# Exp and weighted scores kept in the scores' PSUM banks: a two-layer graph kernel on eight cores

**Profile.** One profiled execution on the slowest core, in us unless ns is written; L12 is line 12 of the kernel. 1 busy time (PEld: TensorE's weight loads), 2 busy tenths in 40 slices (PEclk: granted clock), 3 DMA queues, 4 the chain that ended last, 5 costly groups with the idle time before them and its releaser, 6 DMA issues.

```text
span 89.4 us, 1168 instructions; the slowest of 8 cores (85.8 to 89.4 us)
## 1 busy us (share of the span) xinstructions
PE 76.4 (85%) x417; PEld 66.5 (74%) x417; DVE 63.3 (71%) x151; ACT 30.8 (34%) x59; POOL 24.5 (27%) x26
## 2 busy tenths in 40 slices
PE   5929409999999947899999759999999999999970
PEld 5718307988988726699999457899988987889960
DVE  0012588583778999994689999999698876196480
ACT  5000202526594770630014818870004416023400
POOL 3000040009419997000009980000014000032600
PEclk9999965589999999555999999999999999999999
DMA  0789999997999994000000000000000000000436
GB/s 9 171 217 186 237 307 323 153 66 111 290 342 304 168 309 166 0 0 0 0 0 0 0 7 0 4 0 0 0 0 0 0 7 0 0 0 0 160 110 200
DMA packets 6397, 8.59 MB, mean 96 GB/s; under 512 B 364, under 2 KB 4088, under 8 KB 6392
## 3 DMA queue, kind: packets, MB, share of 16 engines
q1 hardware_dynamic: 6392, 8.53, 38.3%
HBM read 7.48 MB, written 1.05 MB: 95 GB/s over the span
## 4 chain that ended last, share of the span: by engine, by line
PE 38%; issue 27%; POOL 16%; DMA 8%; DVE 5%; SPq 2%; POOLq 0%
PE ps L619 35%; DMA x_in<-x 8%; POOL adj_in L233 7%; POOL x_in L224 5%; POOL rstd L221 4%; PE ps L626 2%; DVE xn L412 2%; DVE nmr L406 1%; DVE st L382 1%; DVE x L609 1%; SPq L188 1%; SPq L185 1%; SPq L184 0%; SPq L186 0%; PE ps L747 0%
## 5 line engine op out<-in xcount | busy, mean ns | idle before, releaser
L221 POOL TENSOR_TENSOR rstd<-ve,neg_half 128x4 f32<-128x4 f32 x4 | 4.6, 1138 | 42.5 <-DVE ve L395 42.5
L233 POOL TENSOR_TENSOR adj_in<-adj_in,mask_all 128x512 f32<-128x512 f32 x8 | 11.5, 1461 | 0.0
L619 PE MATMUL ps<-vh,Ph 128*128 128x258 f32 x32 | 10.0, 334 | 0.4 <-ACT Ph L296 0.4
L619 PE MATMUL ps<-vl,Ph 128*128 128x258 f32 x32 | 9.6, 323 | 0.0
L448 DVE TENSOR_TENSOR Pm<-E,adjT_in 128x512 f32<-128x512 f32 x8 | 8.4, 1080 | 0.7 <-ACT E L292 0.7
L619 PEld LDWEIGHTS ps<-vh,Ph 128*128 128x128 f32 x32 | 7.3, 228 | 0.9 <-ACT Ph L296 0.7
L452 DVE TENSOR_TENSOR Pl<-Pm,Ph 128x512 fp32r<-128x512 f32 x8 | 7.6, 963 | 0.3
L296 ACT ACTIVATE Ph<-Pm 128x512 fp32r<-128x512 f32 x8 | 5.0, 632 | 7.7 <-DVE Pm L448 7.6
L619 PEld LDWEIGHTS ps<-vl,Ph 128*128 128x128 f32 x32 | 7.5, 233 | 0.1
L619 PE MATMUL ps<-wqkT_sb 128*128 128x256 f32 x8 | 3.9, 641 | 3.5 <-DMA wqkT_sb<-wqkT 3.5
L238 POOL TENSOR_TENSOR x<-sv,x 128x256 f32<-128x256 f32 x4 | 2.9, 732 | 14.0 <-ACT sv L314 13.9
(11 more groups left out here) (135 smaller groups left out, 198.2 us busy)
## 6 DMA issues: line engine op xcount, KB each, us to landing
adjT_in<-adjT SPq DMA_DIRECT2D x2, 1024.0 KB, 16.1
adj_in<-adj SPq DMA_DIRECT2D x2, 1024.0 KB, 17.7
wqkT_sb<-wqkT SPq DMA_DIRECT2D x1, 512.0 KB, 9.2
x_in<-x SPq DMA_DIRECT2D x1, 512.0 KB, 10.8
mask_all<-nodemask SPq DMA_DIRECT2D x2, 256.0 KB, 16.2
out<-x SPq DMA_DIRECT2D x2, 256.0 KB, 2.7
out<-x SPq DMA_DIRECT2D x4, 128.0 KB, 2.1
wk_sb<-wk SPq DMA_DIRECT2D x1, 256.0 KB, 3.3
```

Source lines behind the costliest of these rows:

```text
L221: nc.gpsimd.tensor_tensor(rstd[:], ve[:], neg_half[:], ALU.pow).then_inc(rstd_sem, 1)
L233: nc.gpsimd.tensor_tensor(adj_t, adj_t, mask_all[n.number][:], ALU.mult).then_inc(adjm_ready, 1)
L619: mm = nc.tensor.matmul(out_ap, stationary, moving, start=begins and i == 0, stop=ends and i == len(pairs) - 1)
```

**Timings so far.**

- time, median of 3 runs: 89.18 us (88.78 to 89.28)
- profiled execution, slowest core (core 0): 89.4 us
- spans of all cores: 85.8 to 89.4 us
- core 0 / core 4 / core 7: span: 89.4 / 88.3 / 87.8 us
- core 0 / core 4 / core 7: mean granted TensorE clock: 0.924 / 0.996 / 0.961
- core 4: TensorE waits for hTl (L417) / for Ph (L296): 1.7 / 0.8 us
- core 0: PE / DVE / ACT / POOL busy: 85% / 71% / 34% / 27%

**Reference program.**

```python
h = relu(layernorm(x))
query = h @ Wq.T + bq;  keyt = h @ Wk.T + bk;  value = h @ Wv.T + bv
weight = adj * exp(query @ keyt.T)                    # 512 x 512
x = x + (weight / weight.sum(2)) @ value              # layer 0
h = relu(layernorm(x))
q, k = split(h @ Wqk)
w = (1/16) * mask * sum(q * (adj @ (k * mask)), -1)
x = x + softmax(w, axis=1)[:, :, None] * (h @ Wv1)    # layer 1
```

**Change tried.**

`exp_scores` writes its result back into the tile's PSUM bank, `weigh` multiplies there in place, and `P_high` and `P_low` read from there; E and Pm in SBUF are gone. The score banks are thus held until `P_low` has read them. The banks of the projections, the weighted values and layer 1 are dealt anew, and four waits of TensorE change with them: it no longer waits for the exps ahead of `project_s(second)`, `weighted_values(first)` and `project_s2(first)`, it waits for `sTl` of the second graph ahead of its values, and for all four residuals of the first graph only ahead of the second graph's scores, where it waited for one ahead of each tile of values.

```diff
@@ -72,20 +58,23 @@
         ps = ctx.enter_context(nc.psum_tensor("ps", [P, 8, 512], F32))
         BANK_WARM, BANK_ROWS, BANK_BIAS, BANK_M0, BANK_M1 = 5, 6, 4, 2, 7
         BANK_TR = 0
-        BANK_SPROJ = 2
-        BANK_S2PROJ = (2, 6)
+        BANK_SPROJ = (2, 6)
+        BANK_S2PROJ = (6, 2)
         BANK_V = (4, 5, 6, 7)
         BANK_S = (2, 3, 4, 5)
-        BANK_PV = ((4, 5, 6, 7), (0, 1, 6, 7))
-        BANK_S2 = ((4, 5, 2, 3), (5, 2, 0, 6))
-        BANK_V2 = ((4, 1, 7, 6), (5, 2, 4, 0))
-        BANK_SMALL = 3
+        BANK_PV = (0, 1, 2, 3)
+        BANK_S2 = ((4, 5, 6, 7), (5, 6, 0, 2))
+        BANK_V2 = ((4, 1, 3, 2), (5, 6, 4, 0))
+        BANK_SMALL = 7
         m1_psum_rows = ps[:, BANK_M1, :].rearrange("p (k d) -> p k d", k=KD)
 
         def small(n, col, width):
             at = n.number * 256 + col
             return ps[:, BANK_SMALL, at:at + width]
         MAX_COL, SUM_COL = P, P + 8
+
+        def score_bank(t):
+            return ps[:, BANK_S[t]]
 
         def v2_tile(n, t):
             return ps[:, BANK_V2[n.number][t], 0:D]
@@ -119,7 +108,6 @@
         s2Th, s2Tl = sb("s2Th", [P, KD, N], F32R), sb("s2Tl", [P, KD, N], F32R)
         vh, vl = sb("vh", [P, T, VC], F32R), sb("vl", [P, T, VC], F32R)
         e_row = sb("e_row", [P, T])
-        E, Pm = sb("E", [P, T, N]), sb("Pm", [P, T, N])
         Ph, Pl = sb("Ph", [P, T, N], F32R), sb("Pl", [P, T, N], F32R)
         row_inv = sb("row_inv", [P, T])
         st1, st2 = sb("st1", [P, T, 6]), sb("st2", [P, T, 6])
@@ -278,7 +266,7 @@
 
             def sT_high(n, k):
                 act.wait_ge(sT_psum, n.count(KD, k + 1))
-                nc.scalar.activation(sTh[:, k], ps[:, BANK_SPROJ + k], ACT.Identity, bias=sbias[:, k:k + 1]
+                nc.scalar.activation(sTh[:, k], ps[:, BANK_SPROJ[n.number] + k], ACT.Identity, bias=sbias[:, k:k + 1]
                                      ).then_inc(sTh_ready, 1)
 
             def v_high(n, pair):
@@ -289,11 +277,11 @@
             def exp_scores(n, t):
                 act.wait_ge(s_psum, n.count(T, t + 1))
                 act.wait_ge(e_ready, n.count(2, t // 2 + 1))
-                nc.scalar.activation(E[:, t], ps[:, BANK_S[t]], ACT.Exp, bias=e_row[:, t:t + 1]).then_inc(exp_ready, 1)
+                nc.scalar.activation(score_bank(t), score_bank(t), ACT.Exp, bias=e_row[:, t:t + 1]).then_inc(exp_ready, 1)
 
             def P_high(n, t):
                 act.wait_ge(p_ready, n.count(T, t + 1))
-                nc.scalar.activation(Ph[:, t], Pm[:, t], ACT.Identity).then_inc(ph_ready, 1)
+                nc.scalar.activation(Ph[:, t], score_bank(t), ACT.Identity).then_inc(ph_ready, 1)
 
             def h2T_high(n, k):
                 act.wait_ge(h2T_psum, n.count(KD, k + 1))
@@ -425,7 +413,7 @@
 
             def sT_low(n, k):
                 dve.wait_ge(sTh_ready, n.count(KD, k + 1))
-                nc.vector.scalar_tensor_tensor(out=sTl[:, k], in0=ps[:, BANK_SPROJ + k], scalar=sbias[:, k:k + 1],
+                nc.vector.scalar_tensor_tensor(out=sTl[:, k], in0=ps[:, BANK_SPROJ[n.number] + k], scalar=sbias[:, k:k + 1],
                                                in1=f32(sTh[:, k]), op0=ALU.add, op1=ALU.subtract
                                                ).then_inc(sTl_ready, 1)
 
@@ -445,14 +433,14 @@
                 dve.wait_ge(exp_ready, n.count(T, t + 1))
                 if t == 0:
                     dve.wait_ge(adjT_landed[n.number], DMA)
-                nc.vector.tensor_tensor(Pm[:, t], E[:, t], adjT_in[n.number][:, t], ALU.mult).then_inc(p_ready, 1)
+                nc.vector.tensor_tensor(score_bank(t), score_bank(t), adjT_in[n.number][:, t], ALU.mult).then_inc(p_ready, 1)
 
             def P_low(n, t):
                 dve.wait_ge(ph_ready, n.count(T, t + 1))
-                nc.vector.tensor_tensor(Pl[:, t], Pm[:, t], f32(Ph[:, t]), ALU.subtract).then_inc(pl_ready, 1)
+                nc.vector.tensor_tensor(Pl[:, t], score_bank(t), f32(Ph[:, t]), ALU.subtract).then_inc(pl_ready, 1)
 
             def residual(n, t):
-                bank = BANK_PV[n.number][t]
+                bank = BANK_PV[t]
                 dve.wait_ge(pv_psum, n.count(T, t + 1))
                 nc.vector.reciprocal(row_inv[:, t:t + 1], ps[:, bank, D:D + 1]).then_inc(inv_ready, 1)
                 dve.wait_ge(inv_ready, n.count(T, t + 1))
@@ -686,7 +674,7 @@
 
             def weighted_values(n, t):
                 rows_t = slice(t * P, (t + 1) * P)
-                bank = ps[:, BANK_PV[n.number][t], 0:VC]
+                bank = ps[:, BANK_PV[t], 0:VC]
                 if t == 0:
                     pe.wait_ge(vl_ready, n.count(2, 2))
                 for j in range(T):
@@ -788,7 +776,7 @@
             m1_block(1).then_inc(m1_psum, 1)
 
             def project_s(n):
-                project(n, (M0h, M0l), hT[n.number], BANK_SPROJ, hTh_ready, hTl_ready, sT_psum)
+                project(n, (M0h, M0l), hT[n.number], BANK_SPROJ[n.number], hTh_ready, hTl_ready, sT_psum)
 
             def project_s2(n):
                 project(n, (M1h, M1l), h2T[n.number], BANK_S2PROJ[n.number], h2Th_ready, h2Tl_ready, s2T_psum)
@@ -809,22 +797,22 @@
             transpose_h(second)
             scores(first, 2)
             scores(first, 3)
-            pe.wait_ge(exp_ready, 2)
+            pe.wait_ge(e_ready, 2)
             project_s(second)
             pe.wait_ge(v_ones, 1)
-            pe.wait_ge(exp_ready, T)
             for t in range(T):
                 weighted_values(first, t)
 
+            pe.wait_ge(sTl_ready, second.count(KD, KD))
             for t in range(T):
-                pe.wait_ge(x1_ready, first.count(T, t + 1))
                 values(second, t)
+            pe.wait_ge(x1_ready, first.count(T, T))
             scores(second, 0)
             scores(second, 1)
             transpose_h2(first)
             scores(second, 2)
             scores(second, 3)
-            pe.wait_ge(exp_ready, second.count(T, 2))
+            pe.wait_ge(e_ready, second.count(2, 2))
             project_s2(first)
             for t in range(T):
                 weighted_values(second, t)
```

**After the run.** Change in run time: -4.2%.

With exp and its product in the scores' PSUM banks the kernel takes 86.03 us (median of 4 runs, 85.23 to 86.36), beside 89.15 us for the kernel before (median of 4 runs). The ratio of after to before is 0.9576 (95% interval 0.9521 to 0.9632), which on 89.15 us is 3.8 us less. It compares fast runs alone, and so is lower than 86.03 / 89.15: in two of the four runs of after (86.12 and 86.36 us) the cores of one die took over 1% longer at a lower clock. The profiled execution took 85.23 us; its slowest core, core 7, spans 83.4 us.

The account below looks back on a forecast made before the run. TensorE was taken to be bound by VectorE, itself held up by GpSimd. Core 0 would gain 5.5 us, to 84 us; core 4 about 3 us of 88.3 us, then being slowest. Forecast 85.5 us, range 84.3 to 87.5.

Parts of the forecast that it names:

- The bottleneck and the mechanism: Second graph's weighings: TensorE waits for VectorE, whose instructions with all operands in SBUF contend with GpSimd; two take 4.12 us.
- Weighing about 2.7 us less for the pair, Pl another 1 us less: VectorE with scores in PSUM: first two weighings take 1.3 to 1.4 us, some 2.7 us less; Pl another 1 us less.
- The core at the low clock: Core 0: gains waits of 1.8 + 0.4 us and some 3.3 us if the clock holds; 5.5 us, to 84 us.
- The slowest core at full clock: about 3 us less: Core 4, at full clock: gains only its waits, 1.7 + 0.8 us, and some short gaps, about 3 us of 88.3 us.
- The slowest core: After the change, core 4 is the slowest, having gained only about 3 us of 88.3 us.
- From spans to the time: Core 4's 88.3 us less about 3 us makes it the slowest; the time predicted is 85.5 us.
- The wait for xn stays: TensorE's wait of 1.4 us for xn stays: its inputs are still in SBUF and its chain moves forward as a whole.
- The way to the other side: PSUM to PSUM passes twice the present 0.65 us, or a late reader in redealt banks: 89.8 us; slower, chance 0.03.

**Why the prediction was right, and where its sum was off.**

The kernel became faster because VectorE no longer stands in line with GpSimd. Before, `weigh` and `P_low` read both inputs from SBUF while GpSimd masked the adjacency there: the first two weighings took 4.12 us and the next `P_low` 1.78 us. TensorE, which needed hTl (the low part of the second graph's transposed activations) behind them, stood still for 1.7 to 1.8 us on five of the eight cores, and 0.4 to 0.9 us more for Ph. With one input in PSUM a weighing takes 0.70 us and `P_low` 0.68 us, and TensorE's stretch from its first matmul of the second graph's projection to its first matmul of that graph's values fell from 12.27 to 8.60 us on a core at full clock. This 3.67 us is the gain: the measured ratio of 0.9576 is 3.8 us on 89.15 us.

- **The bottleneck and the mechanism.** The prediction read from the trace that VectorE holds TensorE up, and that VectorE in turn is held up by GpSimd in instructions with all operands in SBUF, since an instruction with one PSUM operand took 0.64 us in the same stretch. VectorE as the bottleneck and GpSimd as the cause both held. With GpSimd's masking cut to 4 columns, and nothing else changed in the kernel before, the time went to 0.9501 of before. With the new banks and waits but E and Pm in SBUF it stayed (0.9985). "All operands in SBUF" was not the exact condition for `weigh` and `P_low`: with exp in SBUF and only the product written to PSUM, the two weighings still took 4.12 us, and with exp in PSUM and the product written to SBUF 0.69 us each. Two inputs in SBUF are enough. The forecast did not suffer, as the change puts an input of both instructions into PSUM. The rule is that of the Trainium skill, in "SBUF — State Buffer", section "Who interferes with whom": "A DVE instruction with two SBUF inputs contends with a GpSimd instruction that reads SBUF". By that rule a PSUM output should not help, and the trace agrees, with the 4.12 us just given.
- **Weighing about 2.7 us less for the pair, Pl another 1 us less.** Measured 2.7 us (4.12 us against 2 x 0.70 us) and 1.1 us (1.78 against 0.68 us).
- **A part for each.** The two halves nearly add up: exp in PSUM alone brought the stretch from 12.27 to about 9.9 us, the product in PSUM alone to 11.1 us, which is 2.4 and 1.2 us of the 3.7 us that both bring.
- **The core at the low clock.** The prediction said that core 0 would win its waits and half of a 7 us stretch at a granted clock of 0.51 (the 1.2 GHz level), 5.5 us in all. Its stretch fell from 14.13 to 8.60 us, 5.5 us. In after no core takes longer than 8.61 us there, and each has a clock of 1.00 in it.
- **The slowest core at full clock: about 3 us less.** This term was too small by 0.7 us. On core 4 the stretch fell by 3.67 us (12.27 to 8.60). The prediction added "some short gaps" to the listed waits of 1.7 and 0.8 us, and these gaps come to 1.1 us. From the start of one matmul to the start of the next, the two waits cost 1.9 and 1.0 us more than the usual 0.24 and 0.12 us. The remaining 0.8 us is made of small delays that the list of waits leaves out. The largest, 0.26 us, lies ahead of the last tile of Ph, which ScalarE delivers 0.6 us after the one before it.
- **The slowest core.** The prediction expected core 4 to be the slowest of the kernel after. It was core 7 (83.4 us); core 4 spans 82.8 us, 5.5 us less than before. Of these, 3.67 us are the stretch, and most of the rest (1.7 us) lies ahead of it, where TensorE began the second graph's projection at 29.8 in place of 31.5 us. That start differs among the cores of either kernel by over 3 us, so this part is not put down to the change.
- **From spans to the time.** Here the sum went wrong in a way that hid the step before. It took 3 us from core 4's span of 88.3 us and used the result, 85.3 us, as a time. In the timed executions the device time lies 1.7 to 1.9 us above the span of the slowest core (85.23 us beside 83.4 us for the profiled one of after). By that, a time of 89.15 us answers to a slowest core of about 87.4 us, and the 89.4 us of core 0 to a time of about 91.2 us (both estimates), which is above all four timed runs, 88.78 to 89.28 us. So the spans of that execution were no base to subtract from. The right sum is 89.15 - 3.67 = 85.5 us. That is the figure predicted, but by three errors that cancelled, which is luck: a gain 0.7 us too small and a base span 0.9 us too long, against 1.8 us left out between span and time. Measured were 86.03 us, and 85.4 us by the ratio.
- **The wait for xn stays.** It did: 1.4 us in both. The normalisation of layer 1 (xn) reads and writes SBUF and takes 2.62 us for two instructions beside GpSimd's second masking, against 0.74 us for the second graph, when GpSimd is idle. In the kernel with the masking cut it takes 0.73 us and the wait is gone. That kernel has the lowest ratio of all, 0.9501 (0.9442 to 0.9559), though its interval overlaps that of after, 0.9576 (0.9521 to 0.9632). These instructions have one large input, x, and two columns of scalars, all in SBUF. They are held up as well, so "two large inputs in SBUF" does not name every instruction that waits for GpSimd; no run tells which of their operands matters.
- **The way to the other side.** Slow passes from PSUM to PSUM did not appear: ScalarE's exp takes 0.66 us on average into PSUM and took 0.68 us into SBUF, its rounding 0.60 us from PSUM against 0.63 us. Nor did TensorE meet a late reader of the new banks: it has no wait in the whole stretch, and from there to the end each kernel takes 44.3 to 45.1 us.

One thing stays open: how much the clock adds in other executions. Four of the eight cores of before took 13.06 to 14.13 us for the stretch, at a mean clock of 0.76 to 0.88 in it; the other four, and all eight of after, had 1.00. What a low clock costs can be read from two cores with the same waits (0.5, 1.2, 0.3 and 0.2 us): 13.29 us at 0.87 on core 3 of before, 11.80 us at 1.00 on core 3 of the kernel with the new banks and waits alone. But the clock did not fall after each long wait: of the five cores that waited 1.7 to 1.8 us for hTl, only core 0 lost it. For the median time the clock matters little: in 6 of the 13 timed runs of before the slowest core has a mean clock of 0.997 or more, and their median is 89.8 us, beside 90.0 us for the other seven.

**What to carry to other kernels.**

When one VectorE instruction varies in duration by a factor of two or more (here 0.68 to 2.42 us for the same shape), lay GpSimd's timeline beside it before anything else. An input left in PSUM, or less work on GpSimd in that stretch, removed the queueing here. VectorE works through its program in order, so the gain is what stands behind the slow instruction, not that instruction alone. For a `tensor_tensor` it is an input that must be in PSUM; the output may lie in either. Sum a gain over the whole stretch of the waiting engine, not over its listed waits, and subtract it from the measured time, not from a span of the profile.

**What the runs showed of the hardware.**

In this trace the two engines take turns by whole instructions and do not share. VectorE and GpSimd on core 0 of the kernel before, one instruction a line (start, duration):

```profile
26.52 2.40 POOL L224 TENSOR_TENSOR x_in<-x_in,bv_all 128x1024 f32<-128x1024 f32 x1 [3.18 <-ACT xn L266]
27.06 2.42 DVE L448 TENSOR_TENSOR Pm<-E,adjT_in 128x512 f32<-128x512 f32 x1 [0.74 <-ACT E L292]
28.88 1.75 POOL L233 TENSOR_TENSOR adj_in<-adj_in,mask_all 128x512 f32<-128x512 f32 x1
29.40 1.78 DVE L448 TENSOR_TENSOR Pm<-E,adjT_in 128x512 f32<-128x512 f32 x1
30.59 1.75 POOL L233 TENSOR_TENSOR adj_in<-adj_in,mask_all 128x512 f32<-128x512 f32 x1
31.10 1.78 DVE L452 TENSOR_TENSOR Pl<-Pm,Ph 128x512 fp32r<-128x512 f32 x1
```

The first weighing starts inside GpSimd's bias addition and ends 0.56 us after it (29.48 against 28.92 us), about what it takes alone; GpSimd's first masking then takes 1.75 us in place of some 1.27 us (a quarter of 5.06 us), the difference being the rest of the weighing; the second weighing ends 0.55 us after that masking, and `P_low` ends 0.54 us after the next. So the price for VectorE is about the rest of the GpSimd instruction that is running: 1.8 us behind the addition, of which 1.86 us were left, and 1.1 us behind a masking instruction, of which 1.2 us were left. It depends on when VectorE starts: with exp alone in PSUM, a `P_low` that started just as a masking instruction ended took 0.68 us. Small instructions pay as well: in after, VectorE's nmr (the shift of the normalisation, 4 columns wide, with both inputs in SBUF) takes 1.26 us beside GpSimd's masking, and 0.16 us where the masking is cut.
